# Layer 0's centring and scaling moved from VectorE to ScalarE, column by column, in a two-layer graph kernel

## The edit

For chunks 1 to 13, VectorE writes minus the mean instead of the mean. ScalarE squares `x - mean` straight from the gathered rows with that as its bias, and, after VectorE has made the inverse deviation and minus the mean times it, writes `relu(x * rstd - mean * rstd)` with one activation per column. VectorE's centring and scaling of whole chunks fall away (chunk 0 keeps them), its inverse comes in the first half of the step instead of the second, and the products for the dot term come one column later in the second half.

```diff
-                    act.wait_ge(centered, n + 1)
+                    act.wait_ge(meaned, n + 1)
                 for t in range(first, end):
-                    square = act.activation(sq[:, b, t], xc[:, b, t], ACT.Square, accum_out=vsum[:, b, t:t + 1])
+                    square = act.activation(sq[:, b, t], x_src[:, n * GROUP + t], ACT.Square,
+                                            bias=shift0[:, b, 0, t:t + 1], accum_out=vsum[:, b, t:t + 1])
...
+            def scale_rows(n):
+                b = n % 2
+                act.wait_ge(rstded, n + 1)
+                if n >= 2:
+                    act.wait_ge(prod_done, (n - 1) * GROUP)
+                for t in range(GROUP):
+                    scaled_row = act.activation(h0[:, b, t], x_src[:, n * GROUP + t], ACT.Relu,
+                                                bias=shift0[:, b, 1, t:t + 1], scale=rstd[:, b, t:t + 1])
+                scaled_row.then_inc(normed, 1)
+
             def spread_features(n):
                 b = n % 2
                 act.wait_ge(normed, n + 1)
-                if n >= 2:
-                    act.wait_ge(prod_done, (n - 1) * GROUP)
...
                     deviations(n)
                     hidden_layer(n)
+                    scale_rows(n)
                     spread_features(n)
...
             def row_means(n, b):
                 dve.wait_ge(summed, n + 1)
-                TS(mean[:, b, 0:GROUP], lsum[:, b, 0:GROUP], 1.0 / FEAT, None, ALU.mult).then_inc(meaned, 1)
+                if n == 0:
+                    TS(mean[:, b, 0:GROUP], lsum[:, b, 0:GROUP], 1.0 / FEAT, None, ALU.mult).then_inc(meaned, 1)
+                else:
+                    TS(shift0[:, b, 0], lsum[:, b, 0:GROUP], -1.0 / FEAT, None, ALU.mult).then_inc(meaned, 1)
...
             def invert(n, b):
                 dve.wait_ge(stded, n + 1)
-                dve.reciprocal(rstd[:, b, 0:GROUP], std[:, b, 0:GROUP]).then_inc(rstded, 1)
+                done = dve.reciprocal(rstd[:, b, 0:GROUP], std[:, b, 0:GROUP])
+                if n:
+                    done.then_inc(inverted, 1)
+                    dve.wait_ge(inverted, n)
+                    done = TT(shift0[:, b, 1], shift0[:, b, 0], rstd[:, b, 0:GROUP], ALU.mult)
+                done.then_inc(rstded, 1)
...
                 products(n - 1, 1 - b, 0, (
-                    prepare and (lambda: row_means(n, b)), prepare and (lambda: center(n, b)), None,
-                    back and (lambda: post(n - 2, b, 0)),
+                    prepare and (lambda: row_means(n, b)), None, None,
+                    back and (lambda: post(n - 2, b, 0)), None, None, prepare and (lambda: invert(n, b)),
                 ))
                 products(n - 1, 1 - b, 1, (
-                    back and (lambda: post(n - 2, b, 1)), prepare and (lambda: invert(n, b)),
-                    prepare and (lambda: norm(n, b)), back and (lambda: sum_terms0(n - 2, b)),
-                    prepare and (lambda: dot(n, b)), None, back and (lambda: sum_chunk0(n - 2, b)),
+                    back and (lambda: post(n - 2, b, 1)), None,
+                    None, back and (lambda: sum_terms0(n - 2, b)),
+                    None, prepare and (lambda: dot(n, b)), back and (lambda: sum_chunk0(n - 2, b)),
                 ))
```

More of the change, by code:

```diff
@@ L235, in graph_layers @@
         carve = carver(arena0)
-        xc = carve([2, GROUP, FEAT])
+        xc = carve([GROUP, FEAT])
         sq = carve([2, GROUP, FEAT])
@@ L281, in graph_layers @@
         rstd = sb("rstd", [P, 2, 2 * GROUP])
+        shift0 = sb("shift0", [P, 2, 2, GROUP])
         qr = sb("qr", [P, 2, HALF, MUL, 3])
@@ L373, in graph_layers @@
         vsq_done, vnorm, vstd, idx_src_ready = map(sem, ("vsq_done", "vnorm", "vstd", "idx_src_ready"))
-        squares0 = sem("squares0")
+        squares0, inverted = sem("squares0"), sem("inverted")
         lower_added = sem("lower_added")
@@ L806, in _ @@
             act.wait_ge(centered, 1)
-            act.activation(sq[:, 0], xc[:, 0], ACT.Square).then_inc(squares0, 1)
+            act.activation(sq[:, 0], xc, ACT.Square).then_inc(squares0, 1)
             sort_slots(11, 12)
@@ L1192, in row_means @@
                 dve.wait_ge(summed, n + 1)
-                TS(mean[:, b, 0:GROUP], lsum[:, b, 0:GROUP], 1.0 / FEAT, None, ALU.mult).then_inc(meaned, 1)
+                if n == 0:
+                    TS(mean[:, b, 0:GROUP], lsum[:, b, 0:GROUP], 1.0 / FEAT, None, ALU.mult).then_inc(meaned, 1)
+                else:
+                    TS(shift0[:, b, 0], lsum[:, b, 0:GROUP], -1.0 / FEAT, None, ALU.mult).then_inc(meaned, 1)
             def center(n, b):
                 dve.wait_ge(meaned, n + 1)
-                TT(xc[:, b], x_src[:, chunk_cols(n)], bc(mean[:, b, 0:GROUP], 2, FEAT), ALU.subtract
-                   ).then_inc(centered, 1)
+                TT(xc, x_src[:, chunk_cols(n)], bc(mean[:, b, 0:GROUP], 2, FEAT), ALU.subtract).then_inc(centered, 1)
             def invert(n, b):
                 dve.wait_ge(stded, n + 1)
-                dve.reciprocal(rstd[:, b, 0:GROUP], std[:, b, 0:GROUP]).then_inc(rstded, 1)
+                done = dve.reciprocal(rstd[:, b, 0:GROUP], std[:, b, 0:GROUP])
[4 more added lines that the diff above has]
+                done.then_inc(rstded, 1)
             def norm(n, b):
                 dve.wait_ge(rstded, n + 1)
-                STT(h0[:, b], xc[:, b], 0.0, bc(rstd[:, b, 0:GROUP], 2, FEAT), ALU.max, ALU.mult).then_inc(normed, 1)
+                STT(h0[:, b], xc, 0.0, bc(rstd[:, b, 0:GROUP], 2, FEAT), ALU.max, ALU.mult).then_inc(normed, 1)
             def dot(n, b):
```

## The program it belongs to

```python
def _layernorm(x, axis=-1, eps=1e-05):
    m = jnp.mean(x, axis=axis, keepdims=True)
    v = jnp.var(x, axis=axis, keepdims=True)
    return (x - m) / jnp.sqrt(v + eps)

h = jnp.maximum(_layernorm(x, axis=-1), 0.0)
x = x + _L0_gnn_ref(h, edge_weight, edge_attr_3, edge_index, ...)   # per edge: tensor product, then scatter-add
h = jnp.maximum(_layernorm(x, axis=-1), 0.0)
x = x + _L1_gnn_ref(h, edge_index, ...)                              # attention with softmax per source
return x
```

## Where the time went without the edit

| | |
|---|---|
| median of 3 runs | 1293.82 us (1292.33 to 1294.01) |
| profiled execution | 1293.11 us, span 1291.2 us |
| POOL (GpSimd) busy | 967.2 us, 75% |
| DVE (VectorE) busy | 838.5 us, 65% |
| PE (TensorE) busy | 532.5 us, 41% |
| ACT (ScalarE) busy | 336.6 us, 26% |
| L637 gathers of x | 196 x 1015 ns |
| L650 scatters | 196 x 1000 ns |
| L670 gathers of layer 1 | 2 x 196 x about 945 ns |
| L678 puts | 196 x 973 ns |
| chain that ended last | POOL 44%, issue 15% of the span |

### Profiler output for the unedited kernel

One profiled execution on the slowest core, in us unless ns is written; L12 is line 12 of the kernel. 1 busy time (PEld: TensorE's weight loads), 2 busy tenths in 40 slices (PEclk: granted clock), 3 DMA queues, 4 the chain that ended last, 5 costly groups with the idle time before them and its releaser, 6 DMA issues.

```text
span 1291.2 us, 10304 instructions
## 1 busy us (share of the span) xinstructions
PE 532.5 (41%) x2732; PEld 448.8 (35%) x2732; DVE 838.5 (65%) x1912; ACT 336.6 (26%) x1192; POOL 967.2 (75%) x997
## 2 busy tenths in 40 slices
PE   0499999999921110003344444443412233130000
PEld 0187878787820000002334444433412223120000
DVE  6679999999978887118898879986432624430000
ACT  2435555555123332001222222222220211200000
POOL 6777777777777777677777777777777777777776
PEclk9999999999975555555555555555555555555555
DMA  5999998110000001216566545531102111010000
GB/s 166 224 248 232 237 253 208 27 42 12 12 12 12 11 11 26 79 26 203 173 203 200 187 157 186 192 103 52 53 19 56 26 44 54 16 42 11 12 10 12
DMA packets 149506, 124.28 MB, mean 96 GB/s; under 512 B 119847, under 2 KB 130789, under 8 KB 143236
## 3 DMA queue, kind: packets, MB, share of 16 engines
q1 hardware_dynamic: 115828, 88.01, 23.0%
q0 software_dynamic: 31600, 21.93, 8.8%
q10 hardware_dynamic: 2016, 13.65, 2.6%
HBM read 65.40 MB, written 62.08 MB: 99 GB/s over the span
## 4 chain that ended last, share of the span: by engine, by line
POOL 44%; issue 15%; DMA 0%; POOLq 0%
POOL arena L670 29%; POOL out_dram L678 15%; POOL halves L650 1%; DMA halves<-carry,idx_carry 0%; POOLq L153 0%; POOL end_state L700 0%; POOL out_dram L704 0%; POOL end_row L686 0%; POOLq L675 0%; POOLq L692 0%; POOLq L682 0%
## 5 line engine op out<-in xcount | busy, mean ns | idle before, releaser
L637 POOL DMA_INDIRECT rows<-in_x_dram,idx_src x196 | 199.0, 1015 | 69.9 <-issue 62.2
L650 POOL DMA_INDIRECT halves<-rows,idx_dst x196 | 196.1, 1000 | 61.1 <-issue 60.8
L678 POOL DMA_INDIRECT out_dram<-rows,idx_out x196 | 190.8, 973 | 62.4 <-issue 62.4
L670 POOL DMA_INDIRECT arena<-halves,idx_src x196 | 185.3, 946 | 64.5 <-issue 62.8
L670 POOL DMA_INDIRECT arena<-halves,idx_dst_s x196 | 185.0, 944 | 59.7 <-issue 59.7
L912 PE MATMUL psM<-w2p,arena 65*128 65x384 f32 x392 | 170.7, 522 | 39.3 <-DVE psU L1254 22.5
L923 PEld LDWEIGHTS psR<-prods,ident 128*128 128x128 f32 x896 | 125.0, 197 | 38.6 <-DVE prods L1231 4.6
L1436 DVE TENSOR_REDUCE arena<-arena 128x896 f32<-128x1792 f32 x14 | 28.4, 2031 | 165.6 <-DMA arena<-halves,idx_dst_s 165.6
L1003 PE MATMUL psR<-ident,hd 128*128 128x128 f32 x112 | 30.9, 432 | 227.4 <-DVE hd L1491 227.4
L923 PE MATMUL psR<-prods,ident 128*128 128x112 f32 x896 | 123.8, 278 | 0.6 <-DVE prods L1231 0.6
L1003 PEld LDWEIGHTS psR<-ident,hd 128*128 128x128 f32 x112 | 22.7, 240 | 228.9 <-DVE hd L1491 228.9
(11 more groups left out here) (228 smaller groups left out, 1414.5 us busy)
## 6 DMA issues: line engine op xcount, KB each, us to landing
halves<-paired SPq DMA_DIRECT2D x24, 1024.0 KB, 6.7
paired<-halves SPq DMA_DIRECT2D x24, 1024.0 KB, 7.7
states<-hd ACTq DMA_DIRECT2D x14, 952.0 KB, 4.0
paired<-in_x_dram SPq DMA_DIRECT2D x24, 512.0 KB
out_dram<-prods SPq DMA_DIRECT2D x24, 512.0 KB, 3.1
arena<-dist_row SPq DMA_DIRECT2D x14, 448.0 KB, 6.2
rows<-in_x_dram,idx_src POOLq DMA_INDIRECT x196
halves<-in_x_dram SPq DMA_DIRECT2D x1, 3136.0 KB, 14.5
```

What stands on the lines that cost most here:

```text
L637: pool.indirect_dma_start(x_src[:, c], None, x, bass.IndirectOffsetOnAxis(ap=idx_src[:, c:c + 1], axis=0)).then_inc(x_in[n % 2], DMA)
L650: pool.indirect_dma_start(halves1, bass.IndirectOffsetOnAxis(ap=idx_dst[:, c:c + 1], axis=0), rows[:, c], None, bounds_check=half_bound, o ...
L670: pool.indirect_dma_start(lring[:, b, k * GROUP + t], None, nodes1, bass.IndirectOffsetOnAxis(ap=idx[:, c:c + 1], axis=0)).then_inc(l_in[b ...
L678: pool.indirect_dma_start(out, bass.IndirectOffsetOnAxis(ap=idx_out[:, c:c + 1], axis=0), rows[:, c], None, bounds_check=bound, oob_is_err ...
```

## Timing with the edit

New time over old: 0.9935, so faster.

The changed kernel takes 1284.99 us (median of 4 runs, 1284.42 to 1286.52) against 1293.91 us before (4 runs, 1292.33 to 1294.19). The ratio is 0.9935, 95% interval 0.9918 to 0.9953: 8.9 us faster, where 3 were forecast. The profiled executions are 6.6 us apart (1286.52 and 1293.11 us; spans 1284.7 and 1291.2), since the profiled one of after is the slowest of its four.

The account below looks back on a forecast made before the run. GpSimd's unbroken indirect transfers were taken to set the end, with layer 0 and the sort off the path. From 1293.8 us, about 3 us of removed holds were subtracted, giving 1290.8 us, range 1286.5 to 1295 us.

Parts of the forecast that it names:

- What bounds the kernel: GpSimd's unbroken indirect transfers set the end; layer 0 and the sort have some 20 us to spare, shortening layer 0 gives nothing.
- What left VectorE: Layer 0, chunks 1 to 13: centring and scaling go, one small product comes; about 1 us per chunk, 12 to 13 us.
- The mechanism of the gain: Beside layer 0, a VectorE operation with all operands in SBUF holds back a GpSimd issue that begins inside it.
- The size of the gain: Layer 0's removed holds: 0.15 us mean, two operations in 13 chunks, 3.9 us at most, about 3 us with overlap.
- The sum: Whole kernel: 1293.8 us less 3 us of holds removed in layer 0 gives 1290.8 us.
- The first half: Holds under centring and scaling in 13 chunks of layer 0: 0.15 us mean, 3.9 us at most, about 3 us.
- The second half: All other SBUF operations shift against GpSimd's rhythm, which may add or take a few us by chance; not in the total.
- The way to the other side: Layer 0's shifted long scans and small operands' products meet more issues; time ends near 1297 us; slower given 0.09.

## Review

### Why the prediction was right in direction and too small

The kernel got 8.9 us faster (1293.9 to 1285.0 us) mainly because GpSimd was held less. A hold is what an issue of an indirect transfer takes above its undisturbed time (0.94 us for a gather of x, 0.97 us for a scatter). All holds of the profiled execution fell from 19.4 to 11.8 us: 3.6 us were those under the two operations that left VectorE, and 4.0 us those under the scans of the running sums, which stayed. The forecast was 3 us, and the result lies below its range, whose lower end is 1286.5 us.

**What bounds the kernel: right, with one reservation.** The prediction said that GpSimd's unbroken row of indirect transfers sets the end, and that a shorter layer 0 and an earlier sort pay nothing. With two spare operations back on VectorE, one operand in PSUM, layer 0's chunks (21.51 us) and the sort (ready at 514.7 us) were as long as before the change (21.43 us, 514.4 us), and the kernel took 1284.8 us, like the changed one (1285.0 us). The reservation: GpSimd made 17 issues in such a chunk (one of layer 0's 14 steps), but 16 in a chunk both before and after the change. With 16, the holds of a chunk are what its length leaves over 16 undisturbed issues, 1.25 us apart. So the 0.63 us by which the change shortened a chunk reappear as holds of 0.84 instead of 1.45 us per steady chunk. The shorter chunk wasn't off the path there, as the prediction had it. Whether it alone, with the two operations still holding, would have brought the gain wasn't tested; in the nearest run, operations of VectorE were moved to other places and none was taken away: the chunk got 0.10 us shorter and the last gather of x started 1.3 us earlier (274.2 against 275.5 us), but the kernel's time, 1291.4 us, can't be told from before.

**What left VectorE: right in direction, too large in size.** The prediction took 1 us per chunk off VectorE, 12 to 13 us of layer 0. A chunk became 0.6 us shorter (21.43 to 20.80 us) and the last scan began 6.6 us earlier. TensorE, busy 39.2 of 40 us before, is busy 40.0 now, and VectorE waits 0.5 us of these for it; that this is the cause wasn't tested. ScalarE's scaling was put at 3 us per chunk and took 4.4 us, with 0.31 us between activations whose scale and bias are both tiles; ScalarE was still idle 7.7 of 40 us.

**The mechanism of the gain: right for the operations that were moved, and it is the main cause; as a rule it was put too wide.** The prediction said that an operation of VectorE whose operands all lie in SBUF holds an issue of GpSimd that starts inside it. With the two spare operations back in SBUF the kernel took 1294.2 us; with one of their operands in PSUM, same sizes and places, 1284.8 us. At the same 0.09 us into the operation an issue was held 0.40 us in one and 0 in the other. What the traces tie the holds to is the inputs, not all operands: over all eight of them a sort operation with two inputs in SBUF and its result in PSUM held the scatters that started with 0.17 to 0.26 us of it left by 0.03 to 0.12 us, while reductions and reciprocals, with one input and the result in SBUF, held none of the 40 issues that started with over 0.25 us of them left by over 3 ns (in the kernel before, one that started 0.27 us into a reduction of 0.61 us, at 39.91 us, took its 0.94 us). Short tensor_tensor operations held issues too: the second cross product, 0.50 us long, held 9 gathers and 3 scatters before the change by 0.27 to 0.31 us each. The holds that don't fit this, at a memset and at a tensor_scalar, stand in the last section.

**The size of the gain: the step that failed.** The sum took 0.15 us as the mean hold of two operations in 13 chunks, at most 3.9 us, and booked 3; the other operations' holds were to shift "by chance" and were put at nothing. The first half is about what the traces show: scaling and centring held 12 issues for 3.9 us before, and only the centring of chunk 0 is left, 0.3 us. That it came out is partly luck. The sum spread the starts evenly over an operation, but the scaling was met 9 times of 14, eight of them 0.17 to 0.20 us after its start, and the centring 3 times; and each of these 12 issues lost not the whole rest of the operation but that less 0.13 us, by which the same sum gives 0.09 us as the mean. The second half failed. All holds together fell from 19.4 to 11.8 us, and the scans' alone from 8.8 to 4.8 us, with the same scans of the same length. That isn't chance that averages out. In the steady part of layer 0's gathers nearly every chunk shows the same sequence, each hold moving the issues behind it: before, an issue held 0.3 us by the scaling was followed, four issues on, by one that started 0.03 us into the scan and was held 0.86 us. After the change, the one at the scan starts 0.36 us into it and loses 0.53 us.

One spare operation per chunk, added to the changed kernel, shows the amplification by itself. With a PSUM operand the kernel took 1283.9 us, with SBUF operands 1292.0 us. The spare's own holds were 1.7 us in all (8 issues), but the holds of the whole trace 17.8 instead of 8.9 us, and the times lie 8.1 us apart (6.7 us in the profiled executions). One us of the holds is a scatter that ran into a memset of the sort, in one of the two kernels only. At the same 21.33 us per chunk GpSimd made 17 issues in one and 16 in the other. So the price of an operation that can hold isn't its own mean hold; here it was four to five times its own holds.

**The sum, closed.** In the profiled pair the holds fell by 7.6 us and the last scatter started 6.7 us earlier (525.9 against 532.6). The rest is one wait: ahead of its 114th gather, the second of chunk 8, GpSimd stood idle 3.0 us before and 4.0 us after, with no releaser named. The program's wait for chunk 6's gathers lies one gather earlier, so it doesn't explain the place; the DMA engines are busy for 0.90 of the pause before (161.86 to 164.88 us) and 0.95 of it after (159.34 to 163.35 us). A pause of 1.67 us stands ahead of the 114th scatter too, and that one is the same in every kernel traced. The one in the gathers was 4.5 us with two spare operations that read PSUM, and 2.7 to 3.4 us in the kernels whose gathers ran slowly. So faster gathers give back a microsecond or so there. What GpSimd waits for stays open; it wasn't tested. The medians are 8.9 us apart and the profiled runs 6.6; the trace explains the latter, and no trace here shows one of the faster runs of the changed kernel.

**The way to the other side.** The prediction's strongest one was that the shifted scans and products meet more issues and the time ends near 1297 us. The holds under the scans moved as much as it assumed (4.0 us), but downwards. What would have told the sign ahead stays open: the number of issues per chunk doesn't follow from the chunk's length alone, as the two kernels with one spare operation show, with 16 and 17 issues in 21.33 us.

### What to carry to other kernels

Where GpSimd's indirect transfers set the time, look in the timeline for issues above their undisturbed time and for the VectorE operation in which each starts. Take such operations off VectorE, or give them one PSUM operand: here a PSUM operand in place of an SBUF one was worth 8.1 us of 1292 (one operation per chunk) and 9.4 us of 1294 (two), with VectorE's work unchanged. In a loop with a fixed rhythm don't price a hold by its mean; read one whole chunk, for the first hold can decide whether the following operations hit too: here one of 0.22 us went with 1.4 us per chunk. Count the issues per chunk: here, with 16 before and after, GpSimd went at the pace of VectorE's chunk (21.43 and 20.80 us), and the shorter chunk wasn't free of effect. And give the forecast a range that covers all holds of the loop, here 19 us.

### What was unexpected in the hardware

- The holds of the kernel before are a little shorter than what was left of the operation when the issue started: by 0.13 us at the scaling and the centring (12 issues; one with 0.42 us left was held 0.29 us, at 202.22 us) and at the second cross product (12), and by 0.18 to 0.20 us at the scan (11; one with 1.05 us left was held 0.86 us, at 207.51 us). So these issues ended 0.82 us after a scaling or a centring, 0.81 to 0.85 us after a cross product and 0.75 to 0.78 us after a scan, where an undisturbed gather takes 0.94 us in all. Three scatters that started with 0.11 to 0.13 us of a scaling left weren't held.
- Issues that started 0.11 us ahead of a dot product and 0.14 us ahead of a scan took 0.95 and 0.94 us (205.36 and 206.61 us, with one PSUM spare). Nor were four held that started 0.00 to 0.01 us into a scan (97.66, 139.56, 181.48 and 265.30 us, in the kernel with the scan two columns earlier), while one 0.03 us into it was held 0.86 us before the change.
- Operations with two inputs in SBUF weren't the only ones at which an issue was held. With two spare operations on VectorE that read PSUM, a scatter whose issue started 0.09 us into a memset of 0.76 us (517.07 us; its row in the trace names no input) took 1.72 us, 0.75 more than undisturbed, and ended 0.84 us after the tensor_tensor behind the memset. In the kernel before, a gather whose issue started 0.01 us into a tensor_scalar of 0.23 us with one input in SBUF (21.71 us) took 1.04 us, 0.10 more. What held these two wasn't tested.
- Two steady rhythms were measured at one chunk length: at 21.33 us, 17 issues with about 0.1 us of holds (one PSUM spare) or 16 with 1.4 us (one SBUF spare), told apart by a hold of 0.22 us.
- Activations of 32 columns per partition took 213 ns with neither bias nor scale from a tile (the row sums), 306 ns with a tile as bias (the squares) and 398 ns with tiles as scale and bias (the scaling), all in the kernel after, in the median of 182 each: 93 ns more for the first such operand and 92 ns for the second.
